# A two-layer vision tower on one core: column resize as its own step, normalisation from the evicted tokens, and soft attention with features on the partitions

## The chip, the core and the metric

The kernel runs on one core of a Trainium2 chip. A core has TensorE (PE, with its weight loads PEld), VectorE (DVE), ScalarE (ACT) and GpSimd (POOL), each with an instruction queue of its own, and SyncE (SP), whose queue issues most of the DMAs here. The engines meet only through semaphores. The metric is the device time of one launch in microseconds, and the time quoted is the median of several runs.

## The reference

128 images of 96x96 go through a tokeniser and two layers. Every token has 64 features, every image 64 tokens, so that the state `h` is 8192 tokens of 64 features.

```
h = tok(x)                         # two-level Haar transform, 7 maps resized to 8x8, 7 -> 64 features
h = h + sigmoid_attention(LN(h))   # 8 heads, relu(wv @ Wo)
h = h + moe(LN(h))                 # LN inside again, router picks 2 of 8 experts, all 8 computed
h = h + bn_attention(LN(h))        # see below
h = h + gated_dense_experts(LN(h)) # 8 experts of three products, gate from the mean over images
```

The fourth line is the one that changes most:

```
score = softmax(q @ k^T / 64);  attn = score @ v;  hh = attn @ Wl + bl
mean = mean(hh over all 8192 tokens);  var = mean((hh - mean)^2)
y = relu((hh - mean) * rsqrt(var + 1e-5) * gamma + beta);   return y + x      # x is LN(h)
```

The kernel folds `Wl` into `v`, so that `hh` is the product of the scores with a changed `v`.

## The kernel before

**Layout.** `h` lies with tokens on the 128 partitions, 64 tiles of two images each. Four tiles make a chunk (`CT = 4`), so that there are 16 chunks (`CHUNKS`). The normalised input of a layer is written three times: `xn` (float32), `xcat` (its float16 high part by ACT in `high_part` and its low part by POOL in `low_part`), and, turned by PE (`turn16`), `x16all` with features on the partitions. The sigmoid attention needs it also in float32 (`turn32`, `x32all`).

**Order.** Each engine runs one written list of instructions. `norms_at(t)` says which chunks' statistics are taken in step t, `scales_at(t)` is one step later and `turns_at(t)` two steps later. A normalisation passes DVE (`statistics`), POOL (`roots_of`: add epsilon L641, power -0.5 L618, two or more small products), ACT or DVE (`scale`), ACT (`high_part`), POOL (`low_part`, L664), PE (`turn16`, L1608) and ACT (`x16_out`). Six of eight PSUM banks form a ring (`BankRing`, `plan_ring`): the list of fills is fixed, and a fill waits until the engine named for the fill six before it has emptied the bank. Banks 6 and 7 are used for turns, the router, sums and the like.

**First stage.** Eight groups of 16 images. `tok_rows` (PE) resizes the rows, ACT copies (`copy_rows`), PE turns (`tok_turn_rows`), ACT copies (`copy_z`), and `tok_out` makes the tokens with four products, one for each row operator. Each has K = 96 and 512 columns (8 tokens of a column by 64 features), against `colmaps`, which holds the column resize multiplied by the token weights. `tok_h` (DVE) adds the bias into `hb`; SP stores `hb` to HBM and loads it back into `h` in the order of tokens. `statistics` waits for that load. Between them lies the preparation of weights (`PREP_AT`), with two reductions over the partitions on POOL (`max_over_partitions`, L622).

**Sigmoid attention.** A chunk on PE: `att_v`, a first turn, `att_scores`, `turn32`, `att_q` of the next chunk, a second turn, `att_av`. Chunks that are still to be turned for it are turned inside its first bodies.

**Experts.** A chunk on PE: for k = 0 to 3 the two up products of the next chunk, then the down product `moe_down(k)`. `route_and_turn`, which turns a chunk for the next stage, stands behind k = 0, and `moe_fold` of the chunk before stands ahead of `moe_down(2)`. ACT applies gelu (L887), DVE `weigh`s the down products (L1312), POOL adds the four up (`expert_sum`, L700) and then makes roots and low parts.

**Soft attention.** A chunk on PE: projections of the next chunk, `soft_turn_p`, scores of the next chunk, `soft_out` in two halves. DVE evicts q and v, takes the maximum, subtracts it, sums the exponentials, inverts, and multiplies the output by the inverse (L1380) into `ao`, with tokens on the partitions. POOL adds `ao` up. Then come the mean, the centring of all of `ao`, its squares, their sum, and the coefficients; and for every chunk POOL multiplies (L753) and DVE adds beta, applies relu and adds into `h`, takes the statistics, and the last normalisation follows.

**Dense experts.** The last 111 us. They aren't changed.

## Time and profile before

| what | us |
|---|---|
| median of 3 runs (699.2 to 701.62) | 700.99 |
| the profiled execution's own time | 693.12 |
| its span from first to last instruction | 691.3 |
| busy: PE / DVE / ACT / POOL | 546.9 / 411.7 / 377.6 / 302.6 |
| first stage, to the first `att_q` | 0 to 123.2 |
| sigmoid attention | 123.2 to 263.7 |
| experts | 263.7 to 449.3 |
| soft attention | 449.3 to 503.9 |
| its batch norm up to the coefficients and the first chunk's products | 503.9 to 524.7 |
| adding it and normalising again | 524.7 to 580.5 |
| dense experts | 580.5 to 691.3 |

The profiled execution was 7.87 us faster than the median of the three runs. Stages overlap a little at their borders, which are set by PE's first instruction of a stage or, after soft attention, by the end of the sum over its chunks, by the first chunk's addition of beta and by the last float16 copy. Busy times of PE overlap with its weight loads.

### The profile page before, as it was taken

The page shows a single profiled execution, that of the slowest core. Times are in us where ns is not written, and L with a number is a line of the kernel's source. Part 1 is how long each engine was busy: PE and PEld are TensorE (multiplying, and loading weights), DVE is VectorE, ACT ScalarE, POOL GpSimd, SP SyncE. Part 2 cuts the span into 40 slices and gives each one's busy share as a digit, 9 for nine tenths or more (in the row PEclk, how much of TensorE's full clock was granted, in tenths as well). Part 3 has the DMA queues.
Part 4 walks back from the last instruction along what each step waited for, and adds up shares of the span by engine and source line. Part 5 has one row for each costly group of instructions (what it writes and reads, how often), then busy time and mean ns, then how long its engine had stood idle before and what let it go on. Part 6 is the DMA issues. An engine that isn't in the chain of part 4 may idle for free.

```text
span 691.3 us, 14211 instructions
## 1 busy us (share of the span) xinstructions
PE 546.9 (79%) x5179; PEld 293.4 (42%) x5179; DVE 411.7 (60%) x1209; ACT 377.6 (55%) x737; POOL 302.6 (44%) x506
## 2 busy tenths in 40 slices
PE   2786558848999999759999999779813447899996
PEld 0242235635677776224333333367601334333332
DVE  4045333665655865338797666659976673555565
ACT  1002433957788888757666766334433767355441
POOL 7003254324566565365666667622225882600000
PEclk9975668988999999989999999869955557899999
DMA  9674111100000021033342432000000000001111
GB/s 174 111 161 96 31 31 32 32 1 2 2 3 2 3 84 47 7 105 106 95 124 77 148 115 92 0 2 2 3 0 1 0 1 1 8 16 24 24 23 31
DMA packets 45654, 31.50 MB, mean 46 GB/s; under 512 B 33985, under 2 KB 35841, under 8 KB 45585
## 3 DMA queue, kind: packets, MB, share of 16 engines
q1 hardware_dynamic: 44848, 29.89, 17.1%
q0 software_dynamic: 736, 0.70, 0.6%
q8 instruction: 42, 0.69, 0.4%
q14 instruction: 28, 0.22, 0.1%
HBM read 26.12 MB, written 4.46 MB: 44 GB/s over the span
## 4 chain that ended last, share of the span: by engine, by line
PE 55%; POOL 14%; issue 13%; DVE 9%; ACT 5%; DMA 2%; SPq 1%; POOLq 0%; DVEq 0%; ACTq 0%
PE bank L1506 50%; POOL rstd L618 6%; POOL late L700 4%; PE bank L1608 2%; DMA stage<-in_x_dram 2%; DVE st L1164 2%; ACT arena L887 1%; POOL xcat L664 1%; DVE xn L1179 1%; DVE late L1312 1%; ACT xn L813 1%; PE bank L1615 1%; POOL rstd L641 1%; PE bank L1971 1%; DVE mv L1167 1%
## 5 line engine op out<-in xcount | busy, mean ns | idle before, releaser
L887 ACT ACTIVATE arena<-bank,b1c,wscale 128x512 f32<-128x512 f32 x128 | 93.7, 776 | 47.6 <-PE bank L1506 47.0
L1506 PE MATMUL bank<-x16all,whi 128*128 128x512 f16 (+1 forms) x320 | 109.9, 377 | 3.9 <-ACT arena L887 1.7
L1506 PE MATMUL bank<-x16all,wlo 128*128 128x512 f16 (+1 forms) x320 | 108.9, 373 | 0.0
L700 POOL TENSOR_TENSOR late<-late 128x512 f32<-128x512 f32 x48 | 60.9, 1269 | 62.0 <-DVE late L1312 60.8
L1608 PE MATMUL bank<-ident,xcat 128*128 128x128 f16 x256 | 29.6, 249 | 73.2 <-POOL xcat L664 55.2
L618 POOL TENSOR_TENSOR rstd<-rstd,minus_half 128x4 f32<-128x4 f32 x80 | 84.0, 1050 | 6.3
L1506 PE MATMUL bank<-arena,w 128*64 128x512 f32 x256 | 71.6, 641 | 4.0 <-ACT arena L887 3.9
L779 ACT ACTIVATE x16all<-bank 128x512 f16<-128x512 f16 x64 | 38.0, 594 | 51.2 <-PE bank L1608 51.1
L1312 DVE SCALAR_TENSOR_TENSOR late<-bank,cols,stage 128x512 f32<-128x512 f32 x64 | 47.0, 741 | 31.4 <-PE bank L1506 30.5
L1200 DVE COPY arena<-bank 128x512 f32<-128x512 f32 x80 | 52.5, 686 | 19.8 <-PE bank L1506 19.6
L1506 PEld LDWEIGHTS bank<-x16all,whi 128*128 128x128 f16 (+1 forms) x320 | 29.2, 103 | 79.1 <-ACT arena L887 37.2
L664 POOL TENSOR_TENSOR xcat<-xn,xcat 128x256 f16<-128x256 f32 x64 | 43.4, 684 | 41.4 <-ACT xcat L779 41.2
L1608 PEld LDWEIGHTS bank<-ident,xcat 128*128 128x128 f16 x256 | 19.0, 110 | 94.0 <-issue 40.4
L813 ACT ACTIVATE xn<-h,shift,rstd 128x128 f32<-128x128 f32 (+1 forms) x128 | 48.6, 469 | 10.8 <-POOL shift L659 10.7
L846 ACT ACTIVATE arena<-bank,sig_scale 128x512 f32<-128x512 f32 x64 | 39.2, 686 | 13.9 <-PE bank L1506 13.8
L1506 PE MATMUL bank<-late,zbuf 96*128 96x512 f32 x64 | 46.1, 887 | 0.0
L1480 DVE SCALAR_TENSOR_TENSOR stage<-bank,neg_t,x32all 128x512 f32<-128x512 f32 x64 | 43.6, 745 | 3.7 <-PE bank L1506 1.7
L987 ACT ACTIVATE arena<-bank,t 128x512 f32<-128x512 f32 x64 | 39.0, 687 | 7.4 <-PE bank L1506 7.3
L1506 PE MATMUL bank<-whi,x16all 128*64 128x256 f16 (+2 forms) x448 | 41.1, 240 | 0.0
L1506 PE MATMUL bank<-wlo,x16all 128*64 128x256 f16 (+2 forms) x448 | 40.8, 239 | 0.0
L1164 DVE BATCH_NORM_STATS2 st<-h 128x6 f32<-128x64 f32 x256 | 38.1, 210 | 3.2 <-ACT xn L813 2.4
L641 POOL TENSOR_TENSOR rstd<-mv,ln_eps 128x4 f32<-128x4 f32 x64 | 14.3, 223 | 58.7 <-DVE mv L1167 44.6
(223 smaller groups left out, 1021.4 us busy)
## 6 DMA issues: line engine op xcount, KB each, us to landing
stage<-expert_weights SPq DMA_DIRECT2D x128, 128.0 KB, 3.0
stage<-in_x_dram SPq DMA_DIRECT2D x8, 576.0 KB, 6.8
tokens<-late SPq DMA_DIRECT2D x8, 256.0 KB, 2.0
h<-tokens SPq DMA_DIRECT2D x8, 256.0 KB, 3.0
out_dram<-h SPq DMA_DIRECT2D x16, 128.0 KB, 2.0
arena<-in_L_ffn_W_dram SPq DMA_DIRECT2D x2, 256.0 KB
w<-in_L_ffn_W_dram POOLq DMA_DIRECT2D x1, 256.0 KB, 6.4
x32all<-in_L_attn_Wo_dram SPq DMA_DIRECT2D x2, 128.0 KB, 8.4
```

The costliest lines, as they stand in the source:

```text
L618: return nc.gpsimd.tensor_tensor(dst, src, minus_half_like(src), ALU.pow)
L664: nc.gpsimd.tensor_tensor(xcat[:, n % 4, :, D:2 * D], xn[:, :, n % 4, 0, :], xcat[:, n % 4, :, 0:D], ALU.subtract).then_inc(n_split, 1)
L700: nc.gpsimd.tensor_tensor(y[:, 0, :], y[:, 0, :], y[:, k, :], ALU.add).then_inc(tree_step, 1)
L813: last = nc.scalar.activation(dst, src, ACT.Identity, bias=shift[:, n % 4, t:t + 1], scale=rstd[:, n % 4, t:t + 1])
L846: nc.scalar.activation(dst, bank_of(ck, "att", name)[:, :], func, scale=sig_scale[:, 0:1]).then_inc(act_emptied, 1)
L887: nc.scalar.activation(gbuf[:, ck.u, e, :], bank_of(ck, "up", f"e{e}")[:, :], ACT.Gelu, bias=b1c[:, e:e + 1], scale=scale_of(wscale, "W1") ...
L1164: v.bn_stats(st[:, n % 4, t, :], h[:, c * CT + t, :]).then_inc(ln_stats, 1)
L1200: v.tensor_copy(dst, bank_of(ck, "att", name)[:, :]).then_inc(dve_emptied, 1)
L1312: v.scalar_tensor_tensor(out=prod[:, ck.u, k, :], in0=bank_of(ck, "down", f"k{k}")[:, :], scalar=cols[:, 48 + k:49 + k], in1=bw[:, ck.u, k ...
L1480: v.scalar_tensor_tensor(out=h2w[:, ck.u, k, :].rearrange("p (b f) -> p b f", f=S), in0=bank_of(ck, "two", f"p{k}")[:, :].rearrange("p (b ...
L1506: return mm(out, lhsT, rhs, start=start, stop=stop)
L1608: last = nc.tensor.transpose(d[:, P * t:P * t + P], xcat[:, n % 4, t, :], ident16[:, :])
```

## The change

- **First stage.** `tok_out` is split. `tok_cols` resizes the columns: four products with K = 96, 128 columns and 32 outputs each, into the four quarters of the partitions, so that the 7 maps' values lie there. DVE copies 128 columns out (`ft_copy`). `tok_out` is then one product of 512 columns against `wblk`, a block matrix of the token weights. `colmaps` and the eleven DVE instructions that made it are gone; five small ones (up to `COLUMN_OPS`), and one that makes `wblk`, take their place. The token weights are loaded by eight small DMAs on POOL's queue ahead of its others, in place of one large one on SP's.
- **Normalisation.** `statistics` and `scale` of the first layer read `hb`, six groups deep, and don't wait for the trip through HBM. `x16_out` and `x32_out` put the tokens back in order with a strided write (`image_order`). The steps of a group run one earlier: ten chunks are turned in the first stage where eight were, and attention turns six where it turned eight. Image loads don't queue behind stores on SP; stores follow three groups later.
- **Experts.** Four up products, then two down products, twice for a chunk. `moe_down(k)` waits only for its own gelu. `route_and_turn` stands behind the second down product.
- **Soft attention.** A deeper pipeline: scores of the next chunk, projections of the one after, output of the one before, turn of this one. ACT evicts q too. POOL multiplies the exponentials by the inverse sum before they are turned (`normalise`). The output product has its operands exchanged, so that features lie on the partitions; ACT copies it to `aoT`, and DVE takes `bn_stats` of 256 columns for a chunk.
- **Batch norm.** One `bn_aggr` over the 16 chunks, a product with `fold` that adds the two halves of the partitions, five operations on one column, one power on POOL, and two more. Relu, scale and bias are one ACT instruction for a chunk (`apply_bn`); PE turns the result back (`bn_back`).
- **Last normalisation.** DVE adds into `h`, sums, centres into `xn` (`centre`), sums ACT's squares (`variance`), and multiplies by POOL's root (`scale_dense`).

```diff
-TOKEN_TURNS = 8
+TOKEN_TURNS = 10
+HB = 6
 def norms_at(t):
-        return [2 * t + 12, 2 * t + 13] if t >= -6 else []
+        return [2 * t + 14, 2 * t + 15] if t >= -7 else []
     if t < 2:
-        return [12 + 2 * t, 13 + 2 * t]
+        return [14 + t]
...
+            def tok_cols(g):
+                pe.wait_ge(z_copied, g + 1)
...
+                for o in range(4):
+                    last = fmm(bank[2 + g % 2][32 * o:32 * o + 32, 0:P], colops[:, 32 * o:32 * o + 32], zbuf[:, g % 2, o, :])
             def tok_out(g):
-                for o in range(4):
-                    last = fmm(bank[2 + g % 2][:, :], zbuf[:, g % 2, o, :], colmaps[:, o]..., start=(o == 0), stop=(o == 3))
+                pe.wait_ge(ft_copied, g + 1)
+                fmm(bank[2 + g % 2][:, :], ft[:, g % 2, :], wblk).then_inc(tok_done, 1)
...
             for g in range(GROUPS):                     # DVE
+                if g + 1 < GROUPS:
+                    ft_copy(g + 1)
+                tok_h(g)
                 for n in norms_at(g - GROUPS):
                     statistics(n)
-                tok_h(g)
                 for n in turns_at(g - GROUPS):
                     x32_out(n, bank[5])
...
             def moe_body(ck):                           # PE
-                for k in range(PAIRS):
+                for half in (0, 1):
                     if more:
-                        moe_up(nx, 2 * k)
-                        moe_up(nx, 2 * k + 1)
-                    if k == 0:
-                        ring.wait_emptied(pe, ck, "up", f"e{E - 1}")
-                    if k == 2 and has(ck, -1):
+                        for e in range(4):
+                            moe_up(nx, 4 * half + e)
+                    if half == 1 and has(ck, -1):
                         moe_fold(later(ck, -1))
-                    moe_down(ck, k)
...
+                    moe_down(ck, 2 * half)
+                    moe_down(ck, 2 * half + 1)
+                    (route_and_turn, turn_second)[half](ck.c + CHUNKS, turns_at(ck.c + CHUNKS))
...
+            for i in range(-2, CHUNKS + 1):             # PE
+                if 0 <= i + 1 < CHUNKS:
+                    soft_scores(Chunk(i + 1, (i + 1) % 2, i + 1, False))
+                if i + 2 < CHUNKS:
+                    soft_proj(Chunk(i + 2, i % 2, i + 2, False))
...
+                if 0 <= i - 1:
+                    soft_out(Chunk(i - 1, (i - 1) % 2, i - 1, False))
+                if 0 <= i < CHUNKS:
+                    soft_turn_p(Chunk(i, i % 2, i, False))
...
+            def centre(c):                              # DVE
+                v.tensor_tensor(hc, hc, bank_of(ck, "back", "y")[:, 0:256]..., ALU.add).then_inc(dve_emptied, 1)
+                v.tensor_reduce(rsum[:, n % 4, 0, :], hc, AX.X, ALU.add).then_inc(d_sum, 1)
+                v.scalar_tensor_tensor(out=xn[:, :, n % 4, 0, :], in0=bc(rsum...), scalar=-1.0 / D, in1=hc,
+                                       op0=ALU.mult, op1=ALU.add).then_inc(d_centred, 1)
+            for i in range(CHUNKS + 2):
+                if i >= 2:
+                    scale_dense(i - 2)
+                if i < CHUNKS:
+                    centre(i)
+                if 1 <= i <= CHUNKS:
+                    variance(i - 1)
...
+            for i in range(CHUNKS + 2):                 # POOL
+                if i >= 2:
+                    low_part(i - 2 + 3 * CHUNKS)
+                if 1 <= i <= CHUNKS:
+                    root_dense(Chunk(i - 1, 0, i - 1, False))
```

## Rows read from the trace of the kernel before

**Rows 1.** The page's first line.

```profile
span 691.3 us, 14211 instructions
```

**Rows 2.** Busy times by stretch: from:to, length, engines' busy us, clock, DMA.

```profile
0.00:90.00 90.00, 52.56 (x194) 23.54 (x194) 31.58 (x108) 17.67 (x38) 28.43 (x68) 0.80 0.56 110
90.00:123.20 33.20, 25.58 (x122) 15.53 (x122) 13.80 (x57) 13.62 (x33) 13.03 (x30) 0.82 0.14 40
123.20:184.00 60.80, 47.29 (x694) 33.16 (x695) 39.01 (x112) 42.75 (x90) 24.64 (x52) 0.92 0.03 6
...
321.80:449.30 127.50, 116.50 (x587) 44.29 (x584) 92.54 (x251) 81.30 (x125) 83.17 (x93) 0.97 0.31 95
449.30:503.90 54.60, 46.24 (x908) 37.16 (x908) 42.72 (x125) 22.35 (x51) 15.15 (x22) 0.85 0.01 2
503.90:524.70 20.80, 4.05 (x6) 1.49 (x6) 16.91 (x17) 5.60 (x6) 5.05 (x3) 0.50 0.00 0
524.70:580.50 55.80, 27.23 (x197) 20.57 (x198) 35.48 (x174) 37.43 (x97) 43.16 (x62) 0.51 0.01 1
580.50:691.30 110.80, 102.02 (x594) 38.26 (x593) 61.04 (x112) 49.87 (x84) 10.99 (x16) 0.97 0.09 20
```

**Rows 3.** The chain of waits in the first stage: start, us, what.

```profile
91.54 5.16 PE bank L1506 x8
...
103.49 4.33 PE bank L1506 x8
...
115.02 5.15 PE bank L1506 x8
```

**Rows 4.** The order of time on POOL, around the second reduction over partitions.

```profile
144.21 0.39 POOL L622 PARTITION_ALL_REDUCE wmax<-wmax  x1 [5.65 <-issue]
151.75 0.19 POOL L641 TENSOR_TENSOR rstd<-mv,ln_eps 128x4 f32<-128x4 f32 x1 [7.15 <-issue]
```

**Rows 5.** The order of time on PE, attention's chunk 2.

```profile
156.16 0.58 PE L1608 MATMUL bank<-ident,xcat 128*128 128x128 f16 x4 [8.71 <-issue]
```

**Rows 6.** The chain of waits through one chunk of the experts.

```profile
389.65 1.90 PE bank L1506 x8
...
391.57 0.76 DVE late L1312
...
393.72 1.80 issue
...
395.55 1.26 POOL late L700
...
397.06 1.02 POOL rstd L618
398.07 0.65 POOL xcat L664
...
399.36 1.90 PE bank L1506 x8
```

**Rows 7.** The order of time on DVE, q's eviction in two chunks of soft attention.

```profile
491.97 0.54 DVE L1341 TENSOR_SCALAR x32all<-bank,wscale,bqk 128x256 f32<-128x256 f32 x1
...
494.63 0.54 DVE L1341 TENSOR_SCALAR x32all<-bank,wscale,bqk 128x256 f32<-128x256 f32 x1
```

**Rows 8.** The chain of waits, last normalisation, two chunks.

```profile
568.13 1.20 POOL rstd L618
...
571.35 1.20 POOL rstd L618
```

**Rows 9.** Groups by line, shapes kept apart: count, busy us, mean ns, idle before.

```profile
L738 POOL TENSOR_TENSOR x32all<-x32all,late 128x256 f32<-128x256 f32 x15 | 10.9, 726 | 31.1 <-DVE late L1380 31.1
...
L1422 DVE SCALAR_TENSOR_TENSOR h<-late,h 128x256 f32<-128x256 f32 x16 | 6.8, 425 | 0.5
...
L1363 DVE TENSOR_REDUCE rs<-x32all 128x4 f32<-128x256 f32 x16 | 6.6, 410 | 0.2 <-ACT x32all L932 0.2
...
L1050 DVE COPY arena<-arena 64x512 f32<-64x512 f32 x3 | 1.8, 608 | 0.1
```

More of the change, by code:

```diff
@@ L556, in _ @@
             load_images(3)
-            first, each = 15, 6
+            first, each = 15, 8
             assert len(LATE_LOADS) <= first + (GROUPS - 4) * each
@@ L959, in _ @@
-            act.wait_ge(bn_eps, 1)
-            nc.scalar.activation(bn_y[:, :], bnA[:, :], ACT.Sqrt).then_inc(bn_root, 1)
-            def scale_dense(ck):
-                n = ck.c + 3 * CHUNKS
-                act.wait_ge(n_shift, ck.c + 1)
-                if has(ck, -4):
-                    act.wait_ge(n_split, n - 3)
-                    act.wait_ge(feat_done, ck.c - 3)
-                for t in range(CT):
-                    src = h[:, ck.c * CT + t, :] if not ck.looped else h[:, DS(ck.c * CT + t, 1), :]
-                    last = nc.scalar.activation(xn[:, t, n % 4, 0, :], src, ACT.Identity, bias=shift[:, n % 4, t:t + 1],
-                                                scale=rstd[:, n % 4, t:t + 1])
-                last.then_inc(n_scaled, 1)
@@ L985, in dense_relu @@
+            apply_bn(0)
+            for i in range(CHUNKS + 3):
+                if i + 1 < CHUNKS:
+                    apply_bn(i + 1)
+                if i >= 3:
+                    x16_out(i - 3 + 3 * CHUNKS, bank[6])
+                if 2 <= i < CHUNKS + 2:
+                    high_part(i - 2 + 3 * CHUNKS)
+                if i < CHUNKS:
+                    square(i)
             def dense_relu(ck, stage, k, dst, bias):
@@ L1293, in attention_body @@
                 route(ck.c)
-                if len(turns) == 2:
-                    x32_out(turns[1], bank[6])
+                if turns[-1] < CHUNKS:
+                    x32_out(turns[-1], bank[6])
                 prep_rest(ck.c)
@@ new lines, in _, with bn_back @@
+            pe.wait_ge(bn_all, 1)
+            pe.wait_ge(moe_added, CHUNKS)
+            for e2 in (0, 1):
+                last = fmm(bank[7][64 * e2:64 * e2 + 64, 0:2], fold, bmv[:, :])
+            last.then_inc(bn_half, 1)
+            def bn_back(c):
+                ck = Chunk(c, c % 2, c, False)
+                pe.wait_ge(y_ready, c + 1)
+                ring.wait_free(pe, ck, "back", "y")
+                for t in range(CT):
+                    for e2 in (0, 1):
+                        half = slice(64 * e2, 64 * e2 + 64)
+                        last = fmm(bank_of(ck, "back", "y")[half, D * t:D * t + D], yT[half, c % 2, S * t:S * t + S],
+                                   ident[half, half])
+                last.then_inc(ring_full, 1)
@@ L1904, in dense_one, with dense_turn @@
                 two_pass(bank_of(ck, "one", f"p{k}")[:, :], xs, "U", P * k, P * k + P, True).then_inc(ring_full, 1)
[L1907 to L1911 removed]
+            def dense_turn(c):
+                n = c + 3 * CHUNKS
+                if c >= CHUNKS - 2:
+                    pe.wait_ge(x16_ready, n)
+                    dense_one(c0, c - (CHUNKS - 2))
+                turn16(n, bank[6])
                 for t in range(CT):
[L1913 removed]
+                    last = mm(bank[7][0:D, 0:S], xn[:, t, n % 4, 0, :], fold, start=False, stop=False, skip_group_check=True)
                 last.then_inc(feat_done, 1)
[L1916 removed]
+            bn_back(0)
+            clear_bank7()
+            for i in range(CHUNKS + 2):
+                if i + 1 < CHUNKS:
+                    bn_back(i + 1)
+                if i >= 2:
+                    dense_turn(i - 2)
             dense_one(c0, 2)
```

536 lines of the change are left out of this document (268 added, 268 removed).

## The prediction

> **What bounds the kernel now.** I read the busy times by stretch first, since engines share the 691.3 us [rows 1] very unevenly. In the experts PE is busy 116.5 of 127.5 us, in the unchanged dense experts 102.0 of 110.8. In the first stage it is busy 52.6 of the first 90 us, around the batch norm 4.1 of 20.8, in the last normalisation 27.2 of 55.8, at a clock of 0.5, the lower of its two levels [rows 2]. So for nearly 200 us no engine is full, and the time is a chain from engine to engine. What sets each chain I took from the chain of waits, and single links from the order of time.
>
> In the first stage the chain's last three groups each hold one run of eight PE instructions, the four products of `tok_out`: 5.16, 4.33 and 5.15 us, in groups that follow each other after 11.95 and 11.53 us [rows 3]. In the experts a chunk's chain is a circle of 9.71 us: up and down products on PE 1.90, DVE's weighing 0.76, two sums on POOL, the root 1.02, the low part 0.65, and the turn that lets PE go on [rows 6]. In soft attention DVE evicts q every 2.66 us [rows 7]; in the last normalisation the power comes every 3.22 us [rows 8].
>
> **The first stage.** In the last three groups `tok_out` stands between a group's first turn and its second. Its eight instructions become two of the same 512 columns: 5.16 / 8 x 2 = 1.3 us in place of 4.3 to 5.2, so 3.9 + 3.0 + 3.9 = 10.8 us less. The column products have a quarter of the columns, at most 1.3 us a group, and run a group ahead, while PE waits for low parts. `hb` in place of the HBM trip starts a group's norm earlier. But two things hold the middle of the stage: the weight products, which wait for permuted weights that DVE makes behind group 1's tokens; and the first reduction over partitions. Going through the lists with unchanged durations, I find group 5's turn at 91 us, where it was at 90: what the images' earlier arrival and the lighter `tok_out` give in groups 0 to 4 is eaten by having one more pair of norms behind the reduction, and by `statistics` (about 2 us for a pair), which now stands between `tok_h` and `x32_out`. So 10.8 less 1 for the front and about 0.8 for DVE's new order: **-9 us**. Bounds: 0, if that order makes DVE the chain in every group (3 x 2 us, and the front another 4), and -14, if the front moves up as well.
>
> The strided copies into `x16all` and `x32all` are new. L1050 reads float32 at a stride of 32 bytes and takes 608 ns for 512 columns of 64 partitions [rows 9], 1.19 ns a column, so I take stride as free. The Trainium skill, SBUF — State Buffer, section Specifications (TRN2), speaks against it: a line is 16 bytes, two hits in a line are needed for full bandwidth, and every step to another line is paid for. By the trace such a step costs nothing on DVE's reading side, and no row shows a strided write. If a write took twice its time, the 12 copies on the chain (two a group) would add 12 x 0.6 = 7 us to the sum, a rival below.
>
> **Sigmoid attention.** Of its first 60.8 us PE is busy 47.3 [rows 2]. The largest hole is 8.71 us, in chunk 2, ahead of a turn [rows 5]: POOL does the second reduction, with 5.65 us of nothing before it and 7.15 us behind it until the next root [rows 4], and the low part of that turn is queued behind. The reduction stays. But PE now comes to the turn of chunk 14 only behind `att_scores` and `att_q` (some 3.9 us), and POOL makes one root fewer ahead of it (1.8 us): 8.7 - 5.7 = 3 us stay. With two turned chunks fewer inside the bodies, each with a float32 turn that waits for a copy (about 1.7 us), that is 5.7 + 3.4 = **-9 us**. Bounds: -3 (the two turns alone) and -13 (the hole and the turns gone altogether).
>
> **The experts.** The circle now: turn 0.38, four ups 1.7, fold 1.0, DVE's add and statistics 1.4, weighing 0.76, POOL's sum 1.27, root with its neighbours 1.25, low part 0.65 and latencies of 0.3: 8.7 us; the durations that a chain row shows are from there [rows 6], the turn, fold, add and statistics from the same chunk in the order of time. PE alone: 116.5 us over the 13 chunks of that stretch is 8.96 [rows 2]. The circle was longer because an up pair and a down product more stood in it. ACT reaches the float16 copy behind its third gelu, and must wait there for a turn that comes a product later; that I count as 0.15. Period 9.1 in place of 9.8 (127.5 / 13): 13 x 0.7 = **-9 us**. Bounds: 0, and -11, all that PE idles there. The start of the stage I leave as it is.
>
> **Soft attention.** DVE loses q's eviction (0.54, 0.45 from start to start) and the final product (0.42), and gains statistics of 256 columns, 0.4 by L1363: 2.66 - 0.45 = 2.2. PE comes to 2.4 without its waits, and the way exp, sum, inverse, `normalise` on POOL (0.73 by L738 [rows 9]), turn fits into two periods of 2.4. I take 2.45: 13 x -0.21 = -2.7. The pipeline's end gets longer by `normalise` and the chunk's statistics, +1.2: **-1.5 us**; bounds +3 (if POOL's 0.73 sits on the circle in part) and -4.
>
> **Batch norm and last normalisation.** They take 20.8 + 55.8 = 76.6 us [rows 2]. New: aggregate 0.3, halves 0.5, four small operations and epsilon 1.2, power at most 1.0, two more 0.45, the first `apply_bn` 0.5, turning back at the low clock 1.0: 4.9 us up to the first `centre`, where 20.8 were. Then comes a part that gets slower. DVE's list is `scale_dense(i-2)`, `centre(i)`, `variance(i-1)`; the next `scale_dense` waits for the root that POOL can only begin behind that variance, and DVE has nothing else in front of it. A round: scale 0.42, three instructions of `centre` 0.42 + 0.41 + 0.43 with two waits of 0.04, variance 0.41 [rows 9], then 0.07, 0.2, 0.07, the power 1.02 with DVE idle [rows 6], 0.04: 3.5 us, where the round was 3.22 [rows 8]. Of the work queued behind the waiting `scale_dense`, the next `centre` is the one that hurts; PE waits for it too, but it has room. Filling the round 4.5, 14 rounds 49, the last chunk through POOL, ACT, PE and ACT 5.1: 4.9 + 4.5 + 49 + 5.1 = 63.5, so **-13 us**. Bounds: a round of 4.2, if latencies add up, -3; a round of 3.1, -19.
>
> **The sum.** -9 - 9 - 9 - 1.5 - 13 = -41.5 us. The profiled execution took 693.12 us (span 691.3 and 1.8 around it); the sum gives 651.6. The median shown is 7.9 us above that execution, and I carry this over: **659.5 us**.
>
> **Rivals.**
> 1. The experts stay at 9.8 (0.14). For it: ACT's wait for the later turn sits in front of its fourth gelu, and up 7 waits for just that bank; by my count the two meet within 0.1 us. Against it: PE has the larger claim. 668.5 us.
> 2. The first stage gives nothing (0.10), DVE's order making up for all of it: 668.5 us.
> 3. Strided writes cost double (0.05), the rule named above: 659.5 + 7 = 666.5 us. Against it is L1050.
> 4. More than I count (0.10): first stage -14, attention -13, experts -11: 659.5 - 11 = 648.5 us.
> 5. Two or more of the terms near their small bounds (0.05): about 678 us.
> 6. Slower than before (0.03): in the last normalisation `centre` waits for PE in every round, because `bn_back` stands in one list with a turn that waits for POOL's low part. Then a round is scale 0.42, high part 0.45, low part 0.7, turn and mean product 1.7, turning back 1.0, `centre` 1.35, variance 0.41, root 1.4 = 7.4 us; 14 x 3.9 = 55 more, 714 us. It decides from a round of 3.5 + 41.5 / 14 = 6.5 us. Against it: `bn_back(i+1)` stands ahead of `dense_turn(i-2)`, a round before it is needed.
>
> The likeliest case has 0.53 and a range of its own of 650 to 669. For 8 times in 10 I take 644 to 677, which takes in rivals 1 to 4. A measurement of this kernel can't tell 0.3% (2 us) from no change; faster by more than that has 0.95, within it 0.02, slower 0.03.
>
> **What the profile will show.** The first `att_q` at 114 us, not 123. In attention's chunk 2 a hole of about 3 us. In the experts 9.1 us from one chunk's turn to the next, PE over 95% busy. In soft attention 2.45 us between scores. About 5 us from the last statistics to the first `centre`; then 3.5 us between powers, and behind each variance a wait of DVE for POOL of 1.4 us. The dense experts at 110 us again. The prediction is wrong if the first stage's turns keep a step of 11 to 12 us, if the experts' step stays at 9.7, or if the last rounds take over 4 us.

## The result, and the profile after

The changed kernel takes **680.49 us** (median of four runs, 677.54 to 689.61), the kernel before beside it 700.1: ratio 0.9706, 95% interval 0.9645 to 0.9766. The ratios leave out runs that lie over 1.5% above their kernel's fastest, here the one of 689.61, and the profile of `norm_order` below is of such a run (673.22 us, the others 662.27 to 667.94). A second set, `changed_again`, gave 0.978 (0.9714 to 0.9845). So it is 2 to 3% faster, and far from the 659.5 us forecast, outside the range. The profiled execution took 678.05 us where the sum had said 651.6.

The first view is busy time by stretch of the changed kernel, the borders put at its own landmarks: first turned copy, first `att_q`, last first-layer copy on DVE, last down product, aggregate of the chunks' statistics, start of the gate. The first row is the end of the first stage, up to the first `att_q`.

```profile
core 0: us, PE busy (x) PEld busy (x) DVE busy (x) ACT busy (x) POOL busy (x), PEclk, DMA share, GB/s
...
90.00:121.10 31.10, 19.10 (x95) 13.87 (x96) 17.53 (x71) 21.73 (x35) 12.14 (x28) 0.50 0.23 59
121.10:178.30 57.20, 44.49 (x622) 29.09 (x624) 32.43 (x80) 42.83 (x68) 18.45 (x37) 0.91 0.01 2
178.30:437.40 259.10, 239.70 (x2490) 127.83 (x2488) 175.03 (x514) 187.09 (x345) 160.77 (x256) 0.98 0.21 68
437.40:497.10 59.70, 50.44 (x948) 40.41 (x944) 37.24 (x115) 35.94 (x86) 17.80 (x28) 0.84 0.01 2
497.10:565.50 68.40, 47.51 (x459) 36.30 (x460) 36.09 (x89) 29.79 (x65) 30.50 (x49) 0.50 0.00 1
565.50:676.30 110.80, 103.16 (x594) 38.60 (x593) 61.05 (x112) 48.42 (x82) 11.03 (x16) 0.96 0.09 20
```

The same landmarks in the trace of before lie at 123.2, 177.6, 445.0, 503.9 and 580.5 us of 691.3 [rows 1]; three of them are borders of [rows 2]. Set beside the terms of the forecast:

| stretch | before | after | difference | forecast |
|---|---|---|---|---|
| start to first `att_q` | 123.2 | 121.1 | -2.1 | -9 |
| to the last first-layer copy | 54.4 | 57.2 | +2.8 | -9 |
| rest of attention, experts | 267.4 | 259.1 | -8.3 | -9 |
| soft attention | 58.9 | 59.7 | +0.8 | -1.5 |
| batch norm, last normalisation | 76.6 | 68.4 | -8.2 | -13 |
| dense experts | 110.8 | 110.8 | 0 | 0 |
| sum | 691.3 | 676.3 | -15.0 | -41.5 |

Measurement and forecast part mostly in the first 178 us. The groups by line, shapes kept apart, show one reason at once:

```profile
L793 ACT ACTIVATE x16all<-bank 128x512 f16<-128x512 f16 x64 | 68.0, 1062 | 71.9 <-PE bank L1656 71.5
...
L1218 DVE COPY x32all<-bank 128x512 f32<-128x512 f32 x16 | 17.3, 1083 | 22.2 <-PE bank L1663 22.2
```

A mean of 1062 ns hides two kinds: 48 copies take 0.60 us, and the 16 of the first layer, which write every eighth element, take 2.44 to 2.48. DVE's take 1.08. In order of time, in group 6 of the first stage (PEld and DMA rows left out; the value in brackets is the idle time ahead of an instruction and what ended it):

```profile
96.40 1.06 PE L1663 MATMUL bank<-consts,xn 128*128 128x128 f32 x4
96.64 2.45 ACT L793 ACTIVATE x16all<-bank 128x512 f16<-128x512 f16 x1 [1.14 <-PE bank L1656]
...
97.25 1.91 PE L1549 MATMUL bank<-arena 128*128 128x512 f32 x2
...
99.21 0.69 DVE L1186 TENSOR_TENSOR late<-bank,tokb_b 128x512 f32<-128x512 f32 x1 [0.91 <-PE bank L1549]
99.24 0.59 PE L1656 MATMUL bank<-ident,xcat 128*128 128x128 f16 x4
99.81 0.60 DVE L1196 BATCH_NORM_STATS2 st<-late 128x6 f32<-128x64 f32 x4
...
101.35 0.38 DVE L1199 BATCH_NORM_AGGREGATE mv<-st 128x2 f32<-128x6 f32 x4
101.65 1.05 DVE L1218 COPY x32all<-bank 128x512 f32<-128x512 f32 x1
...
102.85 1.09 PE L1663 MATMUL bank<-consts,xn 128*128 128x128 f32 x4 [3.02 <-DVE x32all L1218]
```

The reader is to see a second thing here. The turn that ended at 97.5 waits in its bank until 101.65, because `tok_h` and two chunks' statistics stand ahead of its eviction in DVE's list, and `tok_h` waits for `tok_out` (two instructions of 1.9 us in all now, where eight took up to 5.16 [rows 3]). PE's second `turn32` then stands 3.02 us. The same wait, 3.0 to 3.1 us, comes in each of the five groups that turn chunks. Before, the eviction followed its turn closely and the wait was 1.25 us in each of four groups:

```profile
98.18 0.63 PE L1615 MATMUL bank<-consts,xn 128*128 128x128 f32 x4 [1.25 <-DVE x32all L1186]
```

### The profile page after: what moved, and what is told of

It is laid out like the page before. It is cut to its first block, busy times and chain, and to the rows that moved or that the text cites. A ratio compares the mean times of both kernels' runs of the same rounds, so it can differ in the third digit from the quotient of the medians.

```text
span 676.3 us, 14647 instructions
## 1 busy us (share of the span) xinstructions
PE 550.6 (81%) x5451; PEld 308.7 (46%) x5451; DVE 391.4 (58%) x1094; ACT 398.5 (59%) x730; POOL 289.3 (43%) x502
## 3 DMA queue, kind: packets, MB, share of 16 engines
q1 hardware_dynamic: 44592, 29.68, 16.2%
## 4 chain that ended last, share of the span: by engine, by line
PE 57%; DVE 14%; ACT 10%; POOL 8%; issue 7%; SPq 3%; DMA 1%; DVEq 0%; POOLq 0%; ACTq 0%
PE bank L1549 51%; POOL rstd L642 4%; ACT x16all L793 3%; ACT arena L909 2%; PE bank L1656 2%; SPq L577 2%; ACT xn L829 1%; DVE xn L1458 1%; POOL late L725 1%; PE bank L1663 1%; PE bank L2036 1%; DVE x32all L1218 1%; POOL xcat L688 1%; DVE xn L1472 1%; DVE xn L1211 1%
## 5 line engine op out<-in xcount | busy, mean ns | idle before, releaser
L1549 PE MATMUL bank<-x16all,whi 128*128 128x512 f16 (+1 forms) x320 | 112.4, 385 | 5.5 <-ACT arena L909 2.5
L793 ACT ACTIVATE x16all<-bank 128x512 f16<-128x512 f16 x64 | 68.0, 1062 | 71.9 <-PE bank L1656 71.5
L909 ACT ACTIVATE arena<-bank,b1c,wscale 128x512 f32<-128x512 f32 x128 | 90.7, 783 | 10.2 <-PE bank L1549 10.2
L1549 PE MATMUL bank<-arena,w 128*64 128x512 f32 x256 | 64.8, 621 | 4.5 <-DVE late L1347 4.3
L642 POOL TENSOR_TENSOR rstd<-rstd,minus_half 128x4 f32<-128x4 f32 x64 | 65.2, 1019 | 5.0
L1235 DVE COPY arena<-bank 128x512 f32<-128x512 f32 x80 | 52.5, 686 | 25.6 <-PE bank L1549 25.5
L1549 PEld LDWEIGHTS bank<-x16all,whi 128*128 128x128 f16 (+1 forms) x320 | 29.7, 105 | 70.5 <-ACT arena L909 24.2
L1549 PE MATMUL bank<-arena 128*64 128x64 f32 (+2 forms) x1056 | 51.5, 237 | 0.1
L793 ACT ACTIVATE arena<-bank 128x512 f32<-128x512 f32 (+1 forms) x56 | 31.9, 591 | 28.1 <-PE bank L1549 27.9
L665 POOL TENSOR_TENSOR rstd<-mv,ln_eps 128x4 f32<-128x4 f32 x48 | 9.9, 206 | 79.6 <-DVE mv L1199 65.8
L1549 PEld LDWEIGHTS bank<-arena 128*64 128x64 f32 (+2 forms) x1056 | 37.9, 141 | 6.8 <-issue 2.5
L1549 PE MATMUL bank<-arena,x32all 64*64 64x256 f32 x512 | 34.5, 400 | 7.8 <-DVE arena L1235 7.8
```

The source lines that it names most:

```text
L642: return nc.gpsimd.tensor_tensor(dst, src, minus_half_like(src), ALU.pow)
L793: return nc.scalar.activation(dst, src, ACT.Copy)
L909: nc.scalar.activation(gbuf[:, ck.u, e, :], bank_of(ck, "up", f"e{e}")[:, :], ACT.Gelu, bias=b1c[:, e:e + 1], scale=scale_of(wscale, "W1") ...
L1235: v.tensor_copy(dst, bank_of(ck, "att", name)[:, :]).then_inc(dve_emptied, 1)
L1549: return mm(out, lhsT, rhs, start=start, stop=stop)
```

## The experiments

Each kernel's landmarks, in microseconds of its profiled execution. "Copy to att_q" is from the first turned copy on ACT to the first `att_q`; "to fifth relu" is from there over the first five chunks of attention.

| kernel | ratio to before (95%) | copy to `att_q` | to fifth relu | last DVE copy to last down |
|---|---|---|---|---|
| before | 1 | 51.2 | 63.3 | 267.4 |
| changed | 0.9706 (0.9645 to 0.9766) | 61.5 | 66.3 | 259.1 |
| changed_again | 0.978 (0.9714 to 0.9845) | 62.4 | 66.7 | 259.4 |
| copies_plain | 0.9577 (0.9549 to 0.9604) | 55.1 | 57.9 | 258.8 |
| copy16_plain | 0.965 (0.9602 to 0.9697) | 61.0 | 58.5 | 258.3 |
| copies_runs | 0.9589 (0.9527 to 0.9652) | 57.5 | 58.9 | 258.7 |
| norm_order | 0.9549 (0.9502 to 0.9595) | 61.9 | 68.3 | 259.0 |
| experts_old | 0.9903 (0.9877 to 0.993) | 58.8 | 68.5 | 269.0 |
| runs_and_norm | 0.936 (0.932 to 0.94) | 57.6 | 59.8 | 259.3 |
| before_strided | 1.0108 (1.0019 to 1.0196) | 54.2 | 69.3 | 264.4 |
| best_warm | 0.9439 (0.9382 to 0.9497) | 66.3 | 56.7 | 258.8 |
| best_early | 0.9226 (0.917 to 0.9282) | 49.5 | 58.6 | 259.5 |
| changed_early | 0.9611 (0.9573 to 0.9649) | 52.6 | 67.0 | 258.8 |

The five executions with the changed kernel's own first stage (`strides`, further down, is the fifth) spread from 58.8 to 62.4 in the first column, so a difference under 4 us there decides nothing by itself. Steadier is the stretch from the first turn of group 5 to `att_q`, 34.4 to 34.9 us in four of the five and 31.4 in `experts_old`.

**The changed kernel again.** `changed_again` is the same kernel once more, beside the other experiments.

> The changed kernel as it is, run beside the next ones on the same chip, so that they can be set against it directly. Both theories: its ratio to the kernel before is 0.970 within 0.006 again; the first stage, the attention and the last normalisation have the lengths of its first profile within 1 us where the granted clock is the same, and where they are not, the clock of that stretch differs.

Measured 0.978 (0.9714 to 0.9845), just outside the 0.964 to 0.976 that was expected; the intervals of the two sets overlap. Attention, the experts (259.4 us), soft attention (59.7) and the last normalisation (68.4) repeat within 0.5 us. The start differs, against the 1 us expected: the first turned copy comes at 63.2 us in place of 59.6, and `att_q` at 125.6 in place of 121.1.

**The strided copies away.** `copies_plain`, both copies side by side:

```
-  copy(image_order(x16all, n), bk[...].rearrange("p (j n) -> p j n", j=CT))
+  copy(x16all[:, c * CN:c * CN + CN], bk[...])
-  v.tensor_copy(image_order(x32all, n), bk[:, :].rearrange("p (j n) -> p j n", j=CT))
+  v.tensor_copy(x32all[:, n * CN:n * CN + CN], bk[:, :])
```

> The changed kernel, in which both copies out of the turned banks (to x16all on ACT, to x32all on DVE) write their 512 columns side by side in place of every eighth one; the order of the tokens inside the images of the first layer is left out by it, nothing else. Theory A, the strided write is what ate the gain of the first stage and of sigmoid attention: ACT's copy is back at 0.60 us (2.4 now) and DVE's at 0.69 (1.08 now), att_q comes at 110 to 114 us in place of 121, attention's 63.7 us up to its steady state become 50 to 54, and the whole comes out 18 to 22 us below the changed kernel, near 658 to 662 us. Theory B, the new order of DVE's list (statistics ahead of the second copy) and the reductions on POOL set these stages, and the copies are slow beside them: att_q stays within 2 us of 121, and the whole gains at most 5 us. The experts and what follows are the same by both.

Measured: the copies are back at 0.60 and 0.68 us, `att_q` comes at 114.1 us, the end of theory A's 110 to 114, and the first five chunks lose 8.3 us, somewhat less than A had (the 63.7 us up to the steady state become 55.4, not 50 to 54). The whole gains only 0.013 to 0.020 of the ratio, 9 to 14 us, not 18 to 22: soft attention took 63.5 us in place of 59.7, at a granted clock of 0.77 where it had been 0.84. Theory B's 5 us at most falls.

`copy16_plain` has the first of the two edits alone.

> As the kernel with both copies plain, but only ACT's float16 copy to x16all writes side by side; DVE's to x32all stays strided. (The order of the tokens inside the images is left out in the float16 copy.) Theory A: the 1.8 us of each ACT copy are nearly all of it and DVE's 0.4 us are the rest, so this gains 80% or more of what the kernel with both plain gains, 15 to 18 us. Theory B (DVE's list sets the stage): at most 3 us, since nothing on DVE changes.

Measured: attention gets nearly all of its gain from the ACT copy (58.5 us), but the first stage stays at 61.0, and 0.006 to 0.013 of the ratio is gained. The share of 80% does not come out. ACT's copy decides in attention; in the first stage DVE's list does (33.9 us from group 5's first turn to `att_q`, where `copies_plain` takes 29.2 and the changed kernel 34.9).

**The same result without the jumps.** `copies_runs` exchanges the loops: a token's four columns are written together, and the bank is read at a stride.

```
+  def token_runs(t, n):
+      at = (n // 2) * 2 * CN
+      return t[:, at:at + 2 * CN].rearrange("p (n j) -> p n j", j=8)[:, :, CT * (n % 2):CT * (n % 2) + CT]
-  copy(image_order(x16all, n), bk[...].rearrange("p (j n) -> p j n", j=CT))
+  copy(token_runs(x16all, n), bk[...].rearrange("p (j n) -> p n j", j=CT))
```

> The changed kernel with the loops of both copies exchanged: for each token the four columns that lie side by side are written together (runs of 8 bytes for float16, of 16 for float32), and the bank is read at a stride of 128 elements instead. The result is the same as before. If the price is one for each jump of the written address, the ACT copy falls to a quarter of its excess, about 1.0 us, and DVE's to 0.7 to 0.8, and the whole gains 12 to 18 us on the changed kernel. If it is one for each jump on either side, or for each element that is not next to its neighbour at its source, the copies stay at 2.4 and 1.08 and nothing is gained; if the strided reading of the bank costs as well, the copies get longer than that and the kernel slower than the changed one.

The groups by line, shapes kept apart, of that kernel:

```profile
L798 ACT ACTIVATE x16all<-bank 128x512 f16<-128x512 f16 x64 | 38.2, 597 | 81.2 <-PE bank L1661 80.9
...
L1223 DVE COPY x32all<-bank 128x512 f32<-128x512 f32 x16 | 10.9, 681 | 18.5 <-PE bank L1668 18.5
```

Both copies run at full speed: nothing at all is left of the price, where 1.0 us was expected for ACT. The whole gains as much as with plain copies (0.9589), 8 to 13 us where 12 to 18 were expected.

**The price by itself.** `strides` adds copies behind the last work; the rest is the changed kernel.

```
+  for k, run in ((1, 1), (2, 1), (4, 1), (8, 1), (4, 2), (2, 4)):
+      probe(copy(strided(x16all, k, run), zb[:, :].rearrange("p (n j) -> p n j", j=run)))
...
```

> The changed kernel with 14 copies on ACT and 12 on DVE added behind its last work, each of 512 columns of 128 partitions and each after the one before it: written side by side, at every second, fourth and eighth element, and in runs of two and four out of eight; to float16 and to float32; from a bank, and also from SBUF at a stride of 2 and 8. It measures the disputed price by itself; the time of the whole is of no interest, some 25 us above the changed kernel. Theory G, the price is one for each piece of 16 bytes that a write touches: on ACT float16 at a stride of 8 takes 2.4 us, at 4 (two elements to a piece) about half of the excess or less, in runs of four 0.6, and float32 at a stride of 4 or 8 as much as float16 at 8, at 2 about half. Theory H, the price is for elements of two bytes that have no neighbour: float16 costs the same 2.4 us at strides of 2, 4 and 8, and float32 costs nothing at any stride on ACT. Reading from SBUF at a stride costs nothing by G, and as much as writing if lines are paid for on both sides.

ACT in order of time: float16 at a stride of 2, 4, 8 (side by side took 0.59), then in runs of two and of four out of eight; from SBUF at a stride of 2 and 8; float32 side by side, at 2, 4, 8, and in runs of four out of eight. A last copy, not shown, reads the bank at a stride of 4 and writes side by side: 0.60.

```profile
680.90 0.74 ACT L794 ACTIVATE x16all<-bank 128x512 f16<-128x512 f32 x1
...
681.67 1.31 ACT L794 ACTIVATE x16all<-bank 128x512 f16<-128x512 f32 x1
...
683.01 2.46 ACT L794 ACTIVATE x16all<-bank 128x512 f16<-128x512 f32 x1
...
685.50 0.68 ACT L794 ACTIVATE x16all<-bank 128x512 f16<-128x512 f32 x1
...
686.22 0.60 ACT L794 ACTIVATE x16all<-bank 128x512 f16<-128x512 f32 x1
...
686.85 0.63 ACT L794 ACTIVATE x16all<-x16all 128x512 f16<-128x512 f16 x1
...
687.51 1.11 ACT L794 ACTIVATE x16all<-x16all 128x512 f16<-128x512 f16 x1
...
688.65 0.60 ACT L794 ACTIVATE x16all<-bank 128x512 f32<-128x512 f32 x1
...
689.28 0.62 ACT L794 ACTIVATE x16all<-bank 128x512 f32<-128x512 f32 x1
...
689.93 1.08 ACT L794 ACTIVATE x16all<-bank 128x512 f32<-128x512 f32 x1
...
691.05 1.10 ACT L794 ACTIVATE x16all<-bank 128x512 f32<-128x512 f32 x1
...
692.18 0.60 ACT L794 ACTIVATE x16all<-bank 128x512 f32<-128x512 f32 x1
```

DVE gives the same: float32 0.68, 0.69, 1.07, 1.09 and 0.69, float16 0.69, 0.73, 1.30, 2.45 and 0.69. Neither theory holds as it was put. A count of 16-byte pieces fits within one element size: float16 takes 2.46 us for 512 pieces (4.8 ns each) and 1.31 for 256, float32 1.08 for 512 (2.1 ns each) at strides of 4 and of 8 alike, and 256 pieces disappear in the copy's own 0.6. But a piece costs over twice as much when it is written by lone float16 elements: runs of two float16 touch 256 pieces too and take 0.68 us, not 1.31. That is H's half. Why it is so no run shows. Reading from SBUF at a stride of 8 is paid for as well, against G, though less than the write is: 1.11 in place of 0.63 on ACT, and on DVE 0.62 in place of 0.43 (float32, stride 8 and 2). Reading the bank at a stride of 128 elements cost nothing (`copies_runs`).

**One part of the change in the kernel before.** `before_strided` has `image_order` and its two copies in the kernel before, and the waits that go with them: `att_q` and `att_scores` wait for both chunks of a pair. It leaves the tokens' order inside the images changed.

> The kernel before with one thing of the change alone: both first-layer copies write every eighth column (the order of the tokens inside the images is changed by that), with the waits that this needs, which are all met long before. Theory A (the strided write costs wherever a turned chunk is on the chain): ACT's copy 2.4 us, DVE's 1.08, and the whole 8 to 20 us slower than the kernel before, ratio 1.012 to 1.03. Theory B (the copies lie beside the chain, and what the changed kernel lost it lost by its own order): under 3 us, ratio below 1.004.

Measured: 2.44 to 2.50 us for ACT's copy, and a ratio of 1.0108, which is 7.6 us: just under A's 8 us, and over B's 3, though the interval (0.2 to 2.0%) reaches into both. By landmarks it is 3.1 us in the first stage and 5.9 over five chunks of attention.

**DVE's order in the first stage.** `best_early` is `runs_and_norm` (below) with

```
+  if turns:
+      x32_out(turns[0], bank[5])
   tok_h(g)
   for n in norms_at(g - GROUPS):
       statistics(n)
-  for n in turns_at(g - GROUPS):
-      x32_out(n, bank[5])
+  if turns:
+      x32_out(turns[1], bank[5])
```

> The kernel with both mends (runs of four, centre ahead of scale in the last normalisation), and a third: in the first stage DVE evicts the first turn of a group before tok_h and the statistics, not behind them. In the profile of that kernel PE stands 2.9 us in each of the last three groups for this copy. Theory K, in the group that holds the small products and in the last group this wait is on the chain: att_q comes 5 to 6 us earlier, 52 to 53 us behind the first turn in place of 58, and the ratio to the kernel before goes from 0.936 to about 0.928. Theory L, the chain of the stage is ACT's scaling behind the second float16 copy, then POOL's low part, in every group, so only the last group's 2.9 us at most are gained: 0.932 to 0.936.

The order of time in group 6, DVE, now: the eviction follows its turn, and tokens and statistics come behind it.

```profile
95.96 0.69 DVE L1223 COPY x32all<-bank 128x512 f32<-128x512 f32 x1 [1.91 <-PE bank L1671]
97.59 0.69 DVE L1191 TENSOR_TENSOR late<-bank,tokb_b 128x512 f32<-128x512 f32 x1 [0.94 <-PE bank L1557]
98.20 0.59 DVE L1201 BATCH_NORM_STATS2 st<-late 128x6 f32<-128x64 f32 x4
```

49.5 us from the first copy to `att_q` in place of 57.6, ratio 0.9226: 8 us, more than the 5 to 6 that K had. This is the fastest kernel of the study, median 643.8 us beside 699.6 of before.

`changed_early` makes the same edit in the changed kernel, its strided copies kept.

> The changed kernel with its strided copies as they are, and in the first stage DVE's eviction of the first turn ahead of tok_h and the statistics. It divides the first stage's missing gain between the strided write and DVE's order, the second of which the prediction had at 0.8 us. Theory K, the order costs its 2.9 us wherever PE's list is the chain, whatever the copies take: att_q comes 5 to 8 us earlier than the 62 us behind the first turn that the changed kernel takes, and the ratio to the kernel before goes from 0.970 to 0.978 down to 0.960 to 0.966. Theory A alone: ACT's list with its copies of 2.4 us is the chain between the groups, so the order is worth under 3 us here and shows its worth only once the copies are short; ratio 0.968 to 0.975.

Measured 52.6 us in place of 58.8 to 62.4, ratio 0.9611. So the order alone is worth 6 to 10 us of the first stage, whether the copies are strided or in runs, and the copies 3 to 4 (57.5 against 61.5, and 49.5 against 52.6; single executions, near the spread named above). K's mechanism holds. It gave more in the first stage than K had, and a ratio within K's 0.960 to 0.966; "A alone" falls.

The 3 us of a group are not on the chain everywhere. From the first turn of group 5 on, the steps to the next group's, to the last group's and to `att_q` are 10.2, 15.7 and 9.0 us in the changed kernel and 10.2, 10.2 and 6.6 in `changed_early`: nothing in group 5, 5.5 us in the group that holds the small products, 2.4 in the last, as K had it. With runs (`runs_and_norm`, `best_early`) it is 9.2, 14.3 and 7.7 against 9.3, 9.0 and 5.8.

**PE's work put back.** `best_warm` is `runs_and_norm` with

```
+  if g >= 5:
+      pe.wait_ge(rows_copied, GROUPS)
+      for _ in range(4):
+          fmm(bank[0][:, :], ident, wblk)
```

> The kernel with both mends, and four float32 products of 512 columns whose result nothing reads, put into PE's list at the end of each of the last three groups of the first stage, where PE waits for low parts anyway. It measures what the lighter tok_out gives back by the clock: the granted clock of this stage was 0.82 before and 0.50 in the changed kernel, and the first products of att_q take 0.63 us in place of 0.38. Theory M, with the work put back the clock is up when att_q starts: 0.38 us each, and the stretch from att_q to the first relu falls by 2 to 3 us; the whole gains that less what the added products (4 x 0.95 at the low clock, 4 x 0.9 at the high) delay: between 3 us faster and 4 slower. Theory N, the clock does not follow this little work: the products of att_q stay at 0.63 and the whole is 3 to 10 us slower.

The order of time on PE, first products of `att_q`, first in the changed kernel:

```profile
121.09 0.58 PE L1549 MATMUL bank<-x16all,whi 128*128 128x512 f16 x1 [1.37 <-DVE x32all L1218]
121.47 0.63 PE L1549 MATMUL bank<-x16all,wlo 128*128 128x512 f16 x1
```

and in `best_warm`:

```profile
126.27 0.38 PE L1554 MATMUL bank<-x16all,whi 128*128 128x512 f16 x1
126.48 0.38 PE L1554 MATMUL bank<-x16all,wlo 128*128 128x512 f16 x1
```

M's mechanism is there: 13.5 us from `att_q` to the first relu in place of the 16.2 of `runs_and_norm`; before it was 13.4. The price was underrated: the added products take 5.3 to 6.2 us a group and push `att_q` back by 8.7. The whole is 0.008 slower, 5.5 us where M had 4 at most, but the two intervals (0.932 to 0.94 and 0.9382 to 0.9497) touch, so that this excess is not shown.

**The experts' order.** `experts_old` puts two ups and one down back.

```
-  for half in (0, 1):
-      ... four moe_up of the next chunk; fold; moe_down(2 * half), moe_down(2 * half + 1); turn
+  for k in range(PAIRS):
+      ... two moe_up; fold at k == 2; moe_down(k); turn at k == 0 and 2
```

> The changed kernel with the experts' order of before: two ups, one down, in place of four ups, two downs, on PE and in the order of the banks. Theory E, the new order gave the 8.5 us that lie between attention's steady state and the last down product (267.4 us before, 259.1 in the changed kernel): this stretch is 266 to 269 us again and the whole 7 to 9 us above the changed kernel. Theory F, these us came from what was changed around it (a turn less in front, another state of the clock), and the order is worth nothing as ACT's wait for the later turn takes what PE gains: the stretch stays within 2 us of 259.

Roots on POOL, in order of time; the first pair is the changed kernel's, the second that of `experts_old`:

```profile
383.98 1.02 POOL L642 TENSOR_TENSOR rstd<-rstd,minus_half 128x4 f32<-128x4 f32 x1
392.82 1.02 POOL L642 TENSOR_TENSOR rstd<-rstd,minus_half 128x4 f32<-128x4 f32 x1
```

```profile
388.69 1.02 POOL L642 TENSOR_TENSOR rstd<-rstd,minus_half 128x4 f32<-128x4 f32 x1
398.40 1.02 POOL L642 TENSOR_TENSOR rstd<-rstd,minus_half 128x4 f32<-128x4 f32 x1
```

8.84 us against 9.71. The stretch is 269.0 us, the ratio 0.9903 against 0.978 on the same chip, 8.6 us. Theory E holds. The first seven steps between roots, in which DVE also routes, don't show it; see below.

**The last normalisation.** `norm_order` makes DVE's round variance, `centre`, `scale_dense`, and POOL's root, low part:

```
-  if i >= 2: scale_dense(i - 2)
-  if i < CHUNKS: centre(i)
-  if 1 <= i <= CHUNKS: variance(i - 1)
+  if 1 <= i <= CHUNKS: variance(i - 1)
+  if i < CHUNKS: centre(i)
+  if 1 <= i <= CHUNKS: scale_dense(i - 1)
```

> The changed kernel with another order in the last normalisation alone: DVE's round is variance, centre, scale_dense of the chunk whose root was started by this variance, and POOL does the root ahead of the low part. Theory C, the round of 3.64 us is DVE's 2.1 us of work and a wait of 1.4 for the root, which nothing covers: with centre behind the variance the wait is covered and the round is 2.5 to 2.8 us, 13 to 16 us less for the 15 rounds, and the whole near 663 to 666 us. Theory D, PE at the low clock (45 of 62.9 us busy, 2.8 a round) or the low part with its turn is next at once: the round stays over 3.2 us and the gain is under 7 us.

A round of the changed kernel, in order of time, DVE and POOL only:

```profile
516.46 0.67 POOL L688 TENSOR_TENSOR xcat<-xn,xcat 128x256 f16<-128x256 f32 x1 [0.99 <-ACT xcat L793]
516.75 0.66 DVE L1458 SCALAR_TENSOR_TENSOR xn<-rsum,h 128x256 f32<-128x256 f32 x1
...
517.33 0.40 DVE L1465 TENSOR_REDUCE rsum<-x32all 128x4 f32<-128x256 f32 x1
...
517.82 0.19 POOL L770 TENSOR_SCALAR rsum<-rsum 128x4 f32<-128x4 f32 x1 [0.70 <-DVE rsum L1465]
518.10 1.01 POOL L642 TENSOR_TENSOR rstd<-rsum,minus_half 128x4 f32<-128x4 f32 x1
...
519.14 0.43 DVE L1472 TENSOR_TENSOR xn<-xn,rstd 128x256 f32<-128x256 f32 x1 [1.41 <-POOL rstd L642]
...
521.74 1.01 POOL L642 TENSOR_TENSOR rstd<-rsum,minus_half 128x4 f32<-128x4 f32 x1
```

and of `norm_order`:

```profile
526.43 1.01 POOL L642 TENSOR_TENSOR rstd<-rsum,minus_half 128x4 f32<-128x4 f32 x1
...
527.41 0.67 POOL L688 TENSOR_TENSOR xcat<-xn,xcat 128x256 f16<-128x256 f32 x1
527.47 0.88 DVE L1472 TENSOR_TENSOR xn<-xn,rstd 128x256 f32<-128x256 f32 x1 [0.17 <-POOL rstd L642]
...
529.05 1.01 POOL L642 TENSOR_TENSOR rstd<-rsum,minus_half 128x4 f32<-128x4 f32 x1
```

3.64 us become 2.62, DVE's wait 1.41 becomes 0.17, and the stage 53.2 us in place of 68.4. Theory C holds for the stage. The ratio, 0.9549, is 11 to 16 us below the changed kernel's two sets. (`runs_and_norm` has the round at 2.62 us too, 39.6 us between its 16 powers.)

Both views show something else. A DVE instruction that POOL's low part overlaps gets longer: the last of `centre` takes 0.65 or 0.66 us in 14 of 16 rounds and 0.42 in the two in which POOL has no low part yet. In `norm_order`, where the low part no longer falls there, it takes 0.42 every time, and `scale_dense`, on which the low part falls now, takes 0.88 in 15 rounds of 16 in place of 0.43. In all of these DVE ends 0.28 us behind POOL. No run changed this alone, and the gain of 15 us is net of it.

**Both mends.** `runs_and_norm` is `copies_runs` and `norm_order` in one.

> The changed kernel with both mends together: the copies in runs of four, and the order of the last normalisation in which centre covers the root. The two lie in stages that do not overlap, so the gains add if nothing else ties them: 8 and 11 us on the changed kernel as measured each alone, so a ratio to the kernel before of 0.940 to 0.947, near 655 us where the kernel before takes 695. If the clock gives back what the shorter stages gain (soft attention ran at 0.74 to 0.79 behind an earlier arrival where it ran at 0.84 before), it stays above 0.950.

0.936, below the interval expected: the gains add, and the clock does not take them back as a whole, though soft attention took 62.7 us here too.

## Why the prediction was wrong, step by step

**The first stage, -9 forecast, -2.1 measured.** The term saw the right gain and the right edit against it: "statistics" now stands between `tok_h` and the eviction. It priced this at 0.8 us. The step failed because it put DVE's two microseconds against DVE's own list and not against PE's, whose second turn waits for that eviction: 3 us a group where it had been 1.25. The runs that move the eviction give back 6 to 10 us over the stage (`changed_early`, `best_early`), nearly all of it in the last two groups. The copies took another 3 to 4, and `tok_out` 1.9 us a group where 1.3 was forecast. Against this the front was better than forecast: group 5's first turn, expected at 91 us, comes at 86.2 in the profile. In order of time on PE, that turn in the kernel before and in the changed one:

```profile
90.48 1.06 PE L1615 MATMUL bank<-consts,xn 128*128 128x128 f32 x4
...
86.23 1.06 PE L1663 MATMUL bank<-consts,xn 128*128 128x128 f32 x4
```

From there `att_q` was to come after 23 us and came after 34.9; with the order mended it is 26.9 and with both mends 24.2. These 5 us in front are partly luck of the execution: in `changed_again` that turn came at 90.7. The forecast of `att_q` at 114 us came true only without them (114.1), and with both mends it is 109.7. Rival 2, DVE's order makes up for all of it, named the mechanism; it had 0.10.

**"So I take stride as free."** This was the second failed step. L1050's 608 ns for 512 columns [rows 9] is 1.19 ns a column, no more than DVE's copy out of a bank takes (0.68 us for 512), and so it looked free. Its proper neighbour is a copy from SBUF to SBUF, and the runs show 0.43 us for that at a stride of 2 and 0.62 at a stride of 8: the row had the price in it, and it read a source in SBUF, while the change writes. The rule that the prediction set aside (the Trainium skill, SBUF — State Buffer, section Specifications (TRN2): 16-byte lines, two hits needed for full bandwidth) was right in kind: float32 at a stride of 2, two to a line, is free here, and at 4 and 8 it is not. By it float16 at a stride of 4, two to a line, would be free too; here that takes 1.31 us against 0.59, so for lone float16 the measurement decides. Rival 3 gave doubling, 7 us and 0.05; ACT's copy took four times, not twice, and the whole cost is 3 to 4 us in the first stage and 7.4 in attention (66.3 against 58.9 us to the fifth relu).

**Sigmoid attention, -9 forecast, +2.8 measured.** The hole of 8.71 us [rows 5] is gone, where 3 us were to stay; no turn waits over 1.7 us any more. From the first to the fifth relu `copies_runs` takes 42.7 us and the kernel before 49.9: -7.2. Against it stand the strided copies, +7.4, and a cost that the forecast had nowhere: before, PE was at the upper clock when `att_q` began (products of 0.38 us), now it is at the lower (0.58 and 0.63), and the stretch to the first relu takes longer, 16.2 us in `copies_runs` against 13.4, and 15.1 in `copies_plain` and `best_early`. The granted clock before `att_q` was 0.82 in the kernel before [rows 2] and is 0.50 from 90 us to `att_q` now, with 19.1 of 31.1 us busy in place of 25.6 of 33.2. `best_warm` shows that it is this: with the work put back the products take 0.38 us and the stretch 13.5. The Trainium skill, TensorE: Matmul & The Clock Gate, Part 1: The HAM clock gate, has it that the gated clock is the default and that activity lifts it. These rows agree.

**The experts, -9 forecast, -8.3 measured.** The direction and the cause were right (`experts_old`), the closeness of the number is in part luck. The step is 8.84 us, better than 9.1, but not everywhere: the first seven steps between roots, in which DVE also routes, take 68.35 us against 68.42 of before (306.78 to 375.13 against 309.21 to 377.63), so that there the step stays near 9.7, one of the prediction's signs of being wrong. The six later ones give 5 us, and some 3 come before the first step, at the stage's start, which the forecast left as it was.

**Soft attention, -1.5 forecast, +0.8 measured.** The step stayed at 2.68 us (2.66 before [rows 7]), not 2.45. The stretch was 59.7 us at a mean clock of 0.84, with 50.4 us of PE busy, and 62.5 to 63.5 at 0.77 to 0.80 in `best_early`, `best_warm`, `copies_plain`, `copies_runs` and `runs_and_norm`, with 52.4 to 54.2 busy: it goes with PE and its clock. That I read only in the windows; no run tested it alone.

**Batch norm and last normalisation, -13 forecast, -8.2 measured.** The 4.9 us up to the first `centre` were 5.1. The mechanism of the round was right: DVE waits 1.41 us for POOL, as named. The size was off twice: a round is 3.64 us, where the terms add up to 3.57 and were written as 3.5 (the last instruction of `centre` takes 0.66 and not 0.43, beside POOL's low part, and the overlaps of neighbouring instructions take most of that back), and between 16 powers lie 15 rounds (54.0 us in the trace), where the sum had 14 and 49. That is the whole of what is missing here.

**Carried over.** The 7.9 us between the profiled execution and the median of before did not hold: 2.4 in the changed kernel. This error was on the other side and is luck: the forecast is 21 us short of the median, where the sum is 26.5 short of the profiled execution.

By size, from the forecast of -41.5 to -15.0 in the profile: DVE's order 8, strided copies 11, the clock at `att_q` 3, the last rounds 5, soft attention 2, attention's own gain 2, experts 1, together 32, and 5 the other way for the front of the first stage (86.2 us in place of 91). The order, the copies and the clock rest on runs; the rounds, attention's own gain, the experts and the front on readings of the traces; soft attention stays open.

## What to carry to other kernels

Before a copy changes its order, find a row with the same direction, the same element size and the same memory on both sides, or measure it. A layout that jumped on the writing side was turned round here, so that the bank is read with the stride and four elements are written side by side, and the whole price was gone. When an edit puts work between a product and its eviction, price it on the engine that waits for the bank, not on the one that does the work. And when a stage on a chain has less for PE to do, look at the granted clock at its end: here the next stage's first products went from 0.38 to 0.63 us.

## What the runs showed of the hardware

Writing 512 lone float16 at a step of 16 bytes takes 2.46 us on ACT and 2.45 on DVE, four times the side-by-side copy, at 8 bytes 1.31, at 4 bytes 0.74; lone float32 at 16 or 32 bytes 1.07 to 1.10 on both. Elements written two (float16) or four (both types) side by side at a step of 16 or 32 bytes cost at most 0.1 us. Reading a bank at a step of 256 bytes (float16, ACT, 0.60) or 512 (float32, DVE, 0.68) costs nothing. POOL was not tried, nor were two float32 side by side.

Where POOL's low part overlapped a DVE instruction that works on SBUF, the last of `centre` took 0.66 us in place of 0.42, and `scale_dense` 0.88 in place of 0.43.
